# The middle stage written out without loops, with its small matrix products in another order

### What is the reference?

```python
def layer(x_input, Wq, Wk, Wv, rescale, proj_w, proj_b, c1a_w, c1b_w, c2_w, coef_emb):  # x_input: (4, 256, 256, 64)
    x_dct = two_dimensional_dct(x_input)                    # per channel, 256 x 256
    x_tri = blocks_of_8x8(x_dct)                            # (4, 1024 blocks, 64 positions, 64 channels)
    q, k, v = l2norm(x_tri @ Wq), l2norm(x_tri @ Wk), x_tri @ Wv   # 4 heads of 16; norms over the 64 positions
    attn = softmax(q k^T * rescale)                         # 16 x 16 for each block and head
    x_low = blocks_back(attn v @ proj_w + proj_b)
    h1 = gelu(conv3x3_depthwise(gelu(conv1x1(x_dct, c1a_w)), c1b_w))
    x_conv = h1 + x_dct
    x_high = gelu(conv1x1(x_conv, c2_w)) + x_conv
    x_out = coef * x_low + (1 - coef) * x_high + x_dct
    return two_dimensional_idct(x_out)

def reference(x, ...):
    return x + layer(group_norm(x), ...)
```

### Which lines change?

The loops of the middle stage are written out, so all 67 periods (64 and three to drain) are straight code on each engine, and the period number is always a Python number. The products of the probabilities with the projection (`project`, 32x32 weights) leave the end of period n and stand in period n+1 among the tiles of `dct` and `c1`; ScalarE's emptying of them moves along. The transposes (`turn`) stand among the last two groups of `norms`. The products of `score` are cut from two parts into four, each followed by an `inverse` product. A semaphore increment of TensorE's own (`settle`) ahead of each group of `low` and `project` goes. On ScalarE the first GELU of the taps (`conv_gelu(n, 0)`) moves ahead of the q and k tiles; VectorE's taps and norm work move to fit, as does one order of two additions on GpSimd.

```diff
-RING = ([("dct", j) for j in range(5)] + [("c1", j) for j in range(5)]
-        + [("qk", 0), ("qk", 1), ("c2", 2), ("qk", 2), ("qk", 3), ("c2", 3), ("qk", 4), ("qk", 5), ("qk", 6), ("qk", 7)]
-        + [("t", j) for j in range(4)] + [("idct", j) for j in range(4)]
-        + [("c2", 0), ("c2", 1)] + [tile for j in range(4) for tile in (("v", j), ("r", j))])
-LAG = {"dct": 0, "c1": 0, "qk": 0, "v": 0, "r": 0, ...
+RING = [("dct", 0), ("dct", 1), ("r", 0), ("dct", 2), ("dct", 3), ("r", 1), ("dct", 4), ("c1", 0), ("r", 2),
+        ("c1", 1), ("c1", 2), ("r", 3), ("c1", 3), ("c1", 4),
+        ("qk", 0), ("qk", 1), ("c2", 2), ("qk", 2), ("qk", 3), ("c2", 3), ("qk", 4), ("qk", 5), ("qk", 6), ("qk", 7),
+        ("t", 0), ("t", 1), ("t", 2), ("t", 3), ("idct", 0), ("idct", 1), ("idct", 2), ("idct", 3),
+        ("c2", 0), ("c2", 1), ("v", 0), ("v", 1), ("v", 2), ("v", 3)]
+LAG = {"dct": 0, "c1": 0, "qk": 0, "v": 0, "r": 1, ...
...
-        def periods(eng, body):
-            for n in range(UNROLL):
-                body(n)
-            with eng.Fori(1, LAST // UNROLL) as s:
-                for u in range(UNROLL):
-                    body((s, u))
-            for n in range(LAST, LAST + 3):
+        def periods(body):
+            for n in range(LAST + 3):
                 body(n)
...
# ScalarE: rows_out among spectrum and first_conv, and then
+                    first_conv(n, 4)
+                    conv_gelu(n, 0)
+                    q_and_k(n, 0)
...
+                    q_and_k(n, 3)
+                    for j in range(4):
+                        turn(n, j)
+                    root(n)
+                    inverse(n, 0)
+                    inverse(n, 1)
+                    inverse(n, 2)
+                    left_scores(n)
+                    inverse(n, 3)
+                    exponent(n)
...
# TensorE
-                def settle():
-                    pe.sem_inc(tile_may_start, 1)
...
-                        wait(pe, probs_ready, n, 1, 1)
+                        wait(pe, probs_ready, n, 1, 0)
...
+                    dct(n, 0)
+                    dct(n, 1)
+                    project(n, 0)
+                    dct(n, 2)
+                    dct(n, 3)
+                    project(n, 1)
+                    dct(n, 4)
+                    c1(n, 0)
+                    project(n, 2)
+                    c1(n, 1)
+                    c1(n, 2)
+                    project(n, 3)
+                    c1(n, 3)
+                    c1(n, 4)
+                    q_and_k(n, 0)
+                    c2(n, 2, 2)
+                    q_and_k(n, 1)
+                    norms(n, 0)
+                    c2(n, 3, 2)
+                    q_and_k(n, 2)
+                    norms(n, 1)
+                    q_and_k(n, 3)
+                    turn(n, 0)
+                    norms(n, 2)
+                    turn(n, 1)
+                    turn(n, 2)
+                    norms(n, 3)
+                    turn(n, 3)
+                    score(n, 0)
+                    inverse(n, 0)
+                    score(n, 1)
+                    inverse(n, 1)
+                    score(n, 2)
+                    inverse(n, 2)
+                    k_norms(n)
+                    score(n, 3)
+                    inverse(n, 3)
+                    c2(n, 0, 1)
+                    c2(n, 1, 1)
+                    low(n)
+                    for j in range(4):
+                        values(n, j)
```

More of the change, by code:

```diff
@@ L47 @@
 LAST = STRIPS * B
-UNROLL = 8
-RING = ([("dct", j) for j in range(5)] + [("c1", j) for j in range(5)]
-        + [("qk", 0), ("qk", 1), ("c2", 2), ("qk", 2), ("qk", 3), ("c2", 3), ("qk", 4), ("qk", 5), ("qk", 6), ("qk", 7)]
-        + [("t", j) for j in range(4)] + [("idct", j) for j in range(4)]
-        + [("c2", 0), ("c2", 1)] + [tile for j in range(4) for tile in (("v", j), ("r", j))])
-LAG = {"dct": 0, "c1": 0, "qk": 0, "v": 0, "r": 0, ("c2", 0): 1, ("c2", 1): 1, ("c2", 2): 2, ("c2", 3): 2,
+RING = [("dct", 0), ("dct", 1), ("r", 0), ("dct", 2), ("dct", 3), ("r", 1), ("dct", 4), ("c1", 0), ("r", 2),
[4 rows of a table added]
+LAG = {"dct": 0, "c1": 0, "qk": 0, "v": 0, "r": 1, ("c2", 0): 1, ("c2", 1): 1, ("c2", 2): 2, ("c2", 3): 2,
        "t": 3, "idct": 3}
@@ L358, in mix_phase @@
         probs_ready = sem("probs_ready")
-        tile_may_start = sem("tile_may_start")
         low_full = sem("low_full")
@@ L366, in mix_phase @@
         WEIGHTS = 2 * (3 + 2 + 1 + 2 + HEADS)
[L368 to L373, removed]
+        tiles_in = [sum(0 <= m - lag < LAST for m in range(n) for lag in RING_LAG) for n in range(LAST + 3)]
         def wait(eng, sem_, n, per, c):
-            value = at(n, per, c)
-            if not isinstance(value, int) or value > 0:
-                eng.wait_ge(sem_, value)
+            if per * n + c > 0:
+                eng.wait_ge(sem_, per * n + c)
         def live(n, lag):
-            return not isinstance(n, int) or 0 <= n - lag < LAST
+            return 0 <= n - lag < LAST
         def par(n, lag):
-            return ((n if isinstance(n, int) else n[1]) - lag) % 2
+            return (n - lag) % 2
         def tiles_before(n, pos):
[L389 to L393, removed]
+            return tiles_in[n] + sum(0 <= n - lag < LAST for lag in RING_LAG[:pos])
         def tile_done(n, *tile):
@@ L399, in bank_freed @@
         def bank_freed(n, *tile):
-            m, pos = n if isinstance(n, int) else 40 + n[1], RING_POS[tile]
-            spot = m * RING_LEN + pos - RING_BANKS
+            spot = n * RING_LEN + RING_POS[tile] - RING_BANKS
             while spot >= 0 and not (spot % RING_LEN < len(RING)
@@ L405, in bank_freed @@
                 spot -= RING_BANKS
[L406 to L409, removed]
+            return tiles_before(spot // RING_LEN, spot % RING_LEN) + 1 if spot >= 0 else 0
         def ring_bank(*tile):
@@ L456, in strip_of @@
                 def strip_of(n, ahead):
[L458 to L461, removed]
+                    return (n + ahead) // B, (n + ahead) % B
                 def load_y(n, ahead):
@@ L489, in period @@
                 def period(n):
-                    u = (n if isinstance(n, int) else n[1]) % B
-                    if u == 2 and live(n, 2):
+                    if n % B == 2 and live(n, 2):
                         load_coef(n)
@@ L553, in period @@
                             square(n, j)
+                    if live(n, 2):
+                        add_p(n, 1, 2)
                     if live(n, 1):
                         add_x(n, 0)
-                    if live(n, 2):
-                        add_p(n, 1, 2)
                     if live(n, 0):
@@ L563, in period @@
                     if live(n, 2):
[L564 to L567, removed]
+                        pool.wait_ge(coef_loaded, (n - 2) // B * 32 + 32)
                         for q in range(4):
@@ L571, in _ @@
                 pool.wait_ge(consts_loaded, 7 * 16)
-                periods(pool, period)
+                periods(period)
             @block.scalar
@@ L584, in two_rows, with spectrum, first_conv @@
                     return bank.rearrange("p (r w) -> p r w", r=2)
[L586 to L603, removed]
+                def spectrum(n, j):
+                    if not live(n, 0):
+                        return
+                    if j == 0:
+                        empty(n, xh[:], two_rows(ring_bank("dct", 0)), ACT.Identity, "dct", 0)
+                        return
+                    if j == 1:
+                        wait(act, p_done, n, 2, -2)
+                    empty(n, rows_view(xd[par(n, 0)], 2 * j - 2, 2),
+                          ring_bank("dct", j).rearrange("p (r w k) -> p r w k", r=2, k=K), ACT.Identity, "dct", j)
+                def first_conv(n, j):
+                    if not live(n, 0):
+                        return
+                    if j == 0:
+                        wait(act, tap_step, n, 18, -18)
+                    rows = slice(0, ROWS, ROWS - 1) if j == 0 else slice(2 * j - 1, 2 * j + 1)
+                    empty(n, h1[par(n, 0)][:, rows, 1:W + 1], two_rows(ring_bank("c1", j)), ACT.Gelu, "c1", j)
                 def q_and_k(n, j):
+                    if not live(n, 0):
+                        return
                     for h in range(2):
@@ L616, in conv_gelu @@
                 def conv_gelu(n, i):
+                    if not live(n, 1):
+                        return
                     wait(act, tap_step, n, 18, 9 * i - 9)
@@ L623, in c2 @@
                 def c2(n, j, lag):
+                    if not live(n, lag):
+                        return
                     wait(act, z_step, n, 8, -8 * lag - 8)
@@ L635, in left_scores, with turn, inverse @@
                                          ).then_inc(left_s_ready, 1)
-                def turn(n):
-                    for j in range(4):
+                def turn(n, j):
+                    if live(n, 3):
```

(176 more changed lines are left out.)

### What did one profiled run look like?

How to read it: one execution, slowest core, us unless ns; L and a number is a source line. 1 busy time by engine, 2 the same in 40 slices (tenths; PEclk the granted TensorE clock), 3 DMA queues, 4 the chain that set the end, 5 groups by cost and what they waited for, 6 DMA issues and landing times. The chain is left out here.

```text
span 4405.8 us, 160269 instructions
## 1 busy us (share of the span) xinstructions
PE 3775.9 (86%) x69392; PEld 2408.5 (55%) x69392; DVE 2700.5 (61%) x3200; ACT 2390.9 (54%) x3721; POOL 1593.0 (36%) x1125
## 2 busy tenths in 40 slices
PE   4788767888998898898889988988888898879998
PEld 1334335666666666666666666666666666533333
DVE  5665425666666566666666556666566665746666
ACT  2445434666665666566656656665666566523332
POOL 0000001555454444455445445454454454510000
PEclk9899877999998989999989989989989899889999
DMA  5575331232222323232222222222322232179999
GB/s 237 228 305 228 152 106 36 46 67 46 63 48 60 63 46 65 46 65 49 56 55 55 60 53 56 55 55 51 63 46 65 46 67 56 31 273 404 404 404 365
DMA packets 738231, 515.08 MB, mean 117 GB/s; under 512 B 610465, under 2 KB 612641, under 8 KB 727329
## 3 DMA queue, kind: packets, MB, share of 16 engines
q1 hardware_dynamic: 694048, 370.88, 30.4%
q10 hardware_dynamic: 34816, 67.12, 3.9%
q0 software_dynamic: 8704, 67.11, 3.7%
HBM read 303.19 MB, written 201.85 MB: 115 GB/s over the span
## 5 line engine op out<-in xcount | busy, mean ns | idle before, releaser
L714 DVE SCALAR_TENSOR_TENSOR psum<-m_h,m_tap_w,psum 128x1024 f32<-128x1024 f32 x1024 | 1314.6, 1284 | 29.4
L718 DVE TENSOR_SCALAR psum<-m_h,m_tap_w 128x1024 f32<-128x1024 f32 x128 | 164.2, 1283 | 997.0 <-ACT m_xc L621 994.8
L526 POOL TENSOR_TENSOR m_hi<-m_hi,m_xc 128x1024 f32<-128x1024 f32 x128 | 303.0, 2367 | 764.0 <-ACT m_hi L581 764.0
L532 POOL TENSOR_TENSOR m_sq<-m_qk 128x512 f32<-128x512 f32 x256 | 266.0, 1039 | 754.9 <-ACT m_qk L609 754.9
L1057 PE MATMUL psum<-i_z_sb,i_idct_h 128*128 128x512 f32 x1024 | 456.9, 600 | 56.2 <-DMA i_z_sb<-z_dram 56.2
L275 PE MATMUL psum<-f_xn,f_dct_h 128*128 128x512 f32 x1024 | 448.6, 601 | 12.8 <-ACT f_xn L235 12.8
L609 ACT ACTIVATE m_qk<-psum 128x512 f32<-128x512 f32 x512 | 307.7, 601 | 186.9 <-PE psum L857 186.9
L857 PEld LDWEIGHTS psum<-m_wqk,m_xd 64*128 64x128 f32 x4096 | 255.2, 191 | 221.0 <-ACT m_qk L609 142.3
L954 PEld LDWEIGHTS psum<-m_wp,m_probs 32*32 32x32 f32 x16384 | 246.5, 106 | 230.4 <-issue 229.2
L838 PE MATMUL psum<-m_dct_w,m_y_st 128*128 128x128 f32 x2560 | 318.9, 286 | 60.1 <-DMA m_y_st<-y_dram 34.4
L1057 PEld LDWEIGHTS psum<-i_z_sb,i_idct_h 128*128 128x128 f32 x1024 | 190.7, 191 | 322.3 <-issue 319.5
(11 more groups left out here) (87 smaller groups left out, 5960.6 us busy)
## 6 DMA issues: line engine op xcount, KB each, us to landing
m_y_st<-y_dram SPq DMA_DIRECT2D x256, 320.0 KB, 5.3
f_x_sb<-x POOLq DMA_DIRECT2D x32, 2048.0 KB, 15.4
y_dram<-f_y_sb SPq DMA_DIRECT2D x64, 1024.0 KB, 7.1
z_dram<-m_out SPq DMA_DIRECT2D x256, 256.0 KB, 3.8
i_z_sb<-z_dram SPq DMA_DIRECT2D x256, 256.0 KB, 11.4
i_x_sb<-x SPq DMA_DIRECT2D x128, 512.0 KB, 13.6
result<-i_o_sb ACTq DMA_DIRECT2D x128, 512.0 KB, 7.5
m_coef<-coef SPq DMA_DIRECT2D x32, 512.0 KB, 6.4
```

The source lines that it names most:

```text
L526: nc.gpsimd.tensor_tensor(part, part, xc[:, rows], ALU.add).then_inc(u_done, 1)
L714: nc.vector.scalar_tensor_tensor(out=conv_acc, in0=rows, scalar=tap_w[:, t:t + 1], in1=conv_acc, op0=ALU.mult, op1=ALU.add).then_inc(tap_s ...
```

### How long did it take before?

| what | value |
|---|---|
| median of 3 runs | 4405.76 us (4398.98 to 4413.0) |
| profiled execution, its time | 4407.47 us |
| profiled execution, its span | 4405.8 us |
| busy PE | 3775.9 us, 86% of the span, 69392 records |
| busy DVE | 2700.5 us, 61% |
| busy ACT | 2390.9 us, 54% |
| busy POOL | 1593.0 us, 36% |
| mean granted TensorE clock | 0.911 |
| instructions loaded by DMA (q8) | 555 packets, 9.09 MB, 0.9% of 16 engines |

### What was expected?

PE's sequence was taken to set the middle stage's 50 us period; 2.3 us of waits and 2.2 us of clock less 0.5 us for ScalarE net 4 us, over 64 periods 256 us: 4,406 to about 4,150 us, range 4,020 to 4,310.

### Faster or slower?

The edit saved 3.5% of the run time.

| | before | after |
|---|---|---|
| median of 3 runs | 4405.76 us (4398.98 to 4413.0) | 4258.12 us (4244.61 to 4262.55) |
| profiled execution, time and span | 4407.47 us, 4405.8 us | 4244.61 us, 4242.9 us |
| mean granted clock | 0.911 | 0.954 |
| busy PE | 3775.9 us, 86% | 3751.9 us, 88% |

The ratio of the runs is 0.9654, 95% interval 0.9624 to 0.9684: 3.5% faster, 148 us by the medians. The first windows row is the middle stage of the changed kernel and answers to the earlier trace rows; the others are single microseconds of one period there. The columns are those of the earlier trace rows.

A forecast was written before the change was run, and what follows sets the result against it.

The forecast's parts named there:

- That PE waits for instructions: Middle stage, PE: "issue" waits ahead of dense small products and at the loop's return are instructions used up faster than they arrive.
- 2.3 us of waits back: Middle stage, PE: of 3.1 us of issue waits a period, long products between short ones and no loop returns recover 2.3.
- 2.2 us from the clock: Middle stage, PE: 9 us a period at half speed cost at most 4.5 us; about half, 2.2 us, comes back.
- 0.5 us for ScalarE at the value tiles: Chain from scores over exponential to value tiles, followed by fewer TensorE products: an estimated charge of 0.5 us a period.
- the gaps would only move: Instruction fetch sets PE's gaps; TensorE also waits for the exponential, 1.5 us a period more: 4,500 us; slower had chance 0.10.

### Why the prediction held in direction and overshot

The change made the kernel faster by 148 us, and I had forecast 256 us, 4 us a period; in the traces a period fell from 49.92 to 47.24 us, by 2.7. The main cause of the measured gain is that long products now stand between the short ones, so that TensorE (PE) waits less for its instructions: with only transposes, scores and inverse products put back in their old order the kernel took 4351.83 us, a ratio of 0.9903 to before, against 0.9654. So 2.5 of the 3.5% come from there, 0.5% from the semaphore increments of TensorE that went, 0.4% from a quicker start of the stage, and 0.1%, not told from zero, from the loops.

**That PE waits for instructions: right.** I read the gaps ahead of dense short products, which the profile puts down to "issue", as instructions used up faster than they arrive. With half as many norm instructions for the same sums, the issue waits fell from 79.0 to 1.4 us in 2,400 us, and the kernel to 4187.78 us, though each group of norms then took PE 1.10 us in place of 0.70. The trace shows the mechanism: instructions come in blocks of 16 KB, 256 of them or 128 records of products with their weight loads, and in the old order the distance from one long wait to the next was each of 89 times, to within 1.4, a whole multiple of 126.6 records. In the six kernels of straight code no two such blocks start less than 3.22 us apart between 1,000 and 3,300 us, and after a wait of more than 0.4 us PE went on a median 1.4 us after a block had landed. So a run of records of which 128 take less than 3.2 us uses up its blocks before the next one is there. 64 norm records take 0.70 us and 64 score records 0.76 us; in the old order these stood side by side. In the new one 64 score records and an inverse product's two take 1.74 us, start to start, which is 3.4 us for 128; a transpose tile's four records and 64 of norms take 1.32 us, 2.5 us for 128:

```profile
2020.81 0.74 PE L893 MATMUL psum<-m_ident,m_z 128*128 128x128 f32 x4
2021.49 0.71 PE L859 MATMUL psum<-m_block_ones,m_sq 128*32 128x2 f32 x64
2022.13 1.23 PE L893 MATMUL psum<-m_ident,m_z 128*128 128x128 f32 x8
...
2025.78 0.76 PE L873 MATMUL psum<-m_qk 64*32 64x32 f32 x64
2026.47 1.13 PE L902 MATMUL psum<-m_zt,m_idct_w 128*128 128x512 f32 x2
2027.52 1.05 PE L873 MATMUL psum<-m_qk 64*32 64x32 f32 x64
```

The first pair keeps pace and the second does not, which is one reason why waits remain.

The Trainium skill, in "Runtime: NRT & Kernel Launch", section "Instruction fetch mechanics", says that instructions are refilled in 16 KiB blocks of 256, and that crossing into the next block costs one DMA tail-bump, "mostly hidden". The size agrees: 8.73 MB in 533 packets. Hidden it is not here: the issue waits are 3.4 us a period in the old order without loops, and 1.6 us in the new one.

**2.3 us of waits back: too much.** This is the first term mis-sized, by a little. I had counted three rows, 3.1 us a period, and left out smaller ones; all issue waits went from 3.4 us (164.3 us over 48.1 periods) to 1.6 us a period (79.0 us over 50.8), 1.9 us. I had put 0.4 us of it at the loops' returns; with the loops alone out, that came back as longer waits elsewhere, and the time stayed the same (ratio 0.9991, 0.9977 to 1.0004).

**2.2 us from the clock: this step failed.** I had taken the 9 us a period at half speed to cost 4.5 us, and half of that to come back. The time at half speed fell further than I thought, from 9.2 to 2.7 us a period, and yet nothing is left of it in the time. From the kernel with the old order of transposes, scores and inverse products, and everything else changed, to the changed one a period loses 1.96 us, and the idle time ahead of norms and scores falls by 2.10 us (from 1.72 + 1.99 to 0.93 + 0.68): the waits alone account for it. PE's time outside its waits is 44.0 us a period in the first and 44.1 in the second. My price of one half was too high: in the old order 2.0 of the 8.2 us at half speed lay in PE's waits, and what ran in the rest did not take twice as long. Score records started 10.4 ns apart at half speed and 8.7 at full speed there, transposes 227 and 143 in the changed kernel. By such spacings I estimate that the clock gave back about 0.9 us, and the cutting into shorter pieces, which the sum had at nothing, took as much. Turn (the transposes) became 0.49 us shorter, though 3.44 us of it had been at half speed, and the inverse products became 1.03 us longer, in pieces between scores and with 1.21 us at half speed in place of 0.12. No run separates the two.

**0.5 us for ScalarE at the value tiles: the right size in the wrong place.** I had charged it for a shorter way from the scores over the exponential to the value products. No value product waits for ScalarE in the changed kernel's list of waits. The first GELU of the taps, now ahead of the q and k tiles, delays them: that wait rose from 28.9 us in 48 periods to 51.8 us in 51, by 0.4 us a period. That the size came out near was luck. The timeline of the changed kernel shows it: the 1.02 us GELU, then the first q and k tile, then PE's wait of 1.01 us.

```profile
2011.82 1.02 ACT L592 ACTIVATE m_xc<-psum 128x1024 f32<-128x1024 f32 x1
...
2012.72 0.60 ACT L579 ACTIVATE m_qk<-psum 128x512 f32<-128x512 f32 x1
...
2014.45 1.16 PE L835 MATMUL psum<-m_wqk,m_xd 64*128 64x128 f32 x16 [1.01 <-ACT m_qk L579]
```

**What the sum left out.** The projection's move, which the forecast gave no term of its own, is worth nothing that can be told from zero: with it alone undone the kernel took 4252.4 us, a ratio of 0.9679 to before against 0.9654. Removing the semaphore increments, also without a term, gave 21 us. That the gaps would only move, the way to a slower kernel that I had named, came true for the loops (4391.51 us, the waits grown elsewhere) and not for the order.

### What carries over to other kernels?

A run of short matrix products can be limited by the supply of instructions: where an engine idles inside a group with no semaphore, count the instructions between two such gaps. If the count is that of one block or of several, either put long products between the short ones or make fewer, wider products; the second, one edit in the norms, gave a further 1.3%, though the wider products themselves took longer. Price lost clock by what each kind of product takes at either level, leave out what was lost while the engine waited, charge the shorter pieces with their own cost, and time a loop's removal alone before crediting it.

### What did the runs show of the hardware?

- Blocks of 256 instructions for PE start at least 3.22 us apart in the six kernels of straight code, 25 ns for each record of a product with its weight load. In the kernel with loops five starts between 1,000 and 3,300 us lie 0.8 to 1.3 us after the one before.
- Writing out loops of eight periods moved the time by 0.09%, not told from zero. The section of the Trainium skill named above says that a taken branch out of the fetched blocks stalls, and that kernels prefer to be written out. The 20.9 us of waits put down to five returns in the trace of before agree with the first; the time does not bear out a gain.
- The clock fell without any wait right ahead of it. The windows are of the kernel with half the norm instructions; PE was busy in every microsecond from 2,044 us on, with q and k products, transposes and norms, and the clock fell to 0.50 at 2,048.9 us.

```profile
2046.00:2047.00 1.00, 1.00 (x18) 0.98 (x15) 0.80 (x1) 0.68 (x2) 0.74 (x1) 1.00 0.02 5
2047.00:2048.00 1.00, 1.00 (x23) 0.86 (x24) 0.00 (x0) 0.97 (x2) 1.00 (x2) 1.00 0.00 0
2048.00:2049.00 1.00, 1.00 (x22) 0.98 (x20) 0.41 (x2) 0.11 (x1) 1.00 (x1) 0.93 0.00 0
2049.00:2050.00 1.00, 1.00 (x65) 0.68 (x65) 1.00 (x1) 0.55 (x1) 1.00 (x2) 0.50 0.00 0
2050.00:2051.00 1.00, 1.00 (x27) 0.60 (x12) 0.01 (x1) 0.98 (x2) 1.00 (x1) 0.50 0.06 16
2051.00:2052.00 1.00, 1.00 (x2) 0.00 (x0) 0.34 (x1) 0.61 (x2) 0.93 (x1) 0.50 0.00 0
```

  In that kernel, where PE hardly waits, most periods without such a fall take 45.4 us and those with one of 3.4 us take 46.7 us: there the clock does cost 1.3 us.
